# A recommendation tower on one core: class 0's sums by half-partition matmuls, and three more fields by one-hots

**Profiler page.** The page is one execution under the profiler, slowest core; times in us unless marked ns, Lnnn a source line. Parts: engine busy times, 40 slices in busy tenths (PEclk is TensorE's granted clock), DMA queues, the critical chain, the costliest instruction groups (busy, mean ns, idle before and its releaser), DMA issues.

```text
span 252.6 us, 6252 instructions
## 1 busy us (share of the span) xinstructions
PE 235.3 (93%) x2491; PEld 218.2 (86%) x2491; DVE 151.5 (60%) x428; ACT 131.2 (52%) x267; POOL 160.5 (64%) x168
## 2 busy tenths in 40 slices
PE   0599989899896999999999999999999999999995
PEld 0266557898796999999999999999999999999994
DVE  7969799999999273942770493179048407901001
ACT  0277754568255507634963574496358448635121
POOL 5777778787777777777777777777777773000000
PEclk9999999999999999999999999999999999999999
DMA  5981003743611300311222031112213121210200
GB/s 116 343 226 34 13 13 76 212 129 71 182 36 48 74 17 16 75 48 23 51 41 58 13 76 40 35 32 55 54 16 72 27 43 18 52 38 7 59 3 1
DMA packets 14800, 16.07 MB, mean 64 GB/s; under 512 B 4908, under 2 KB 12640, under 8 KB 14777
## 3 DMA queue, kind: packets, MB, share of 16 engines
q1 hardware_dynamic: 9625, 13.10, 19.3%
q0 software_dynamic: 5152, 2.65, 6.8%
HBM read 10.05 MB, written 0.00 MB: 40 GB/s over the span
## 4 chain that ended last, share of the span: by engine, by line
PE 83%; DVE 5%; DMA 4%; ACT 4%; issue 2%; SPq 1%; DVEq 0%
PE banks L816 36%; PE banks L824 21%; PE banks L802 6%; PE banks L885 5%; PE banks L863 4%; PE banks L853 3%; PE banks L854 2%; ACT wr_mem L1078 2%; DMA sums<-sums 2%; DMA dense_sb<-in_dense_t 2%; DVE u_mem L651 2%; DVE wr_mem L519 2%; PE banks L785 1%; PE banks L845 1%; DVE one_hot L519 1%
## 5 line engine op out<-in xcount | busy, mean ns | idle before, releaser
L446 POOL DMA_INDIRECT rows<-in_tbl,idx x161 | 158.9, 987 | 49.9 <-issue 48.8
L816 PE MATMUL banks<-blocks,pairs 128*123 128x108 f32 (+1 forms) x1024 | 93.1, 250 | 3.2 <-issue 2.2
L816 PEld LDWEIGHTS banks<-blocks,pairs 128*123 128x123 f32 (+1 forms) x1024 | 91.5, 168 | 4.2 <-issue 2.9
L1024 ACT ACTIVATE sums<-banks 123x432 f32<-123x432 f32 (+2 forms) x104 | 55.5, 538 | 42.5 <-PE banks L816 40.1
L824 PE MATMUL banks<-sums,wr_mem 115*128 115x128 f32 (+3 forms) x496 | 58.7, 276 | 1.0 <-ACT wr_mem L1078 0.8
L824 PEld LDWEIGHTS banks<-sums,wr_mem 115*128 115x128 f32 (+3 forms) x496 | 56.7, 192 | 1.6 <-ACT wr_mem L1078 1.0
L1004 ACT ACTIVATE blocks<-feats 32x640 f32<-32x640 f32 (+1 forms) x64 | 36.3, 567 | 6.3 <-DVE banks L535 5.6
L647 DVE TENSOR_TENSOR h_sb<-banks,h_dense 128x512 f32<-128x512 f32 x7 | 4.8, 691 | 55.9 <-PE banks L854 55.9
L552 DVE TENSOR_TENSOR pairs<-banks,feats 128x512 f32<-128x512 f32 (+3 forms) x32 | 33.7, 1052 | 0.0
L546 DVE TENSOR_TENSOR pairs<-banks,feats 128x128 f32<-128x128 f32 (+8 forms) x116 | 30.5, 327 | 0.1
L533 DVE STREAM_TRANSPOSE feats<-rows 128x192 f32<-128x192 f32 (+3 forms) x27 | 14.6, 539 | 11.0 <-DMA rows<-in_tbl,idx 11.0
(11 more groups left out here) (73 smaller groups left out, 190.9 us busy)
## 6 DMA issues: line engine op xcount, KB each, us to landing
rows<-in_tbl,idx POOLq DMA_INDIRECT x161, 2.4
sums<-sums SPq DMA_DIRECT2D x8, 216.0 KB
hot_idx<-in_hot_ids SPq DMA_DIRECT2D x4, 320.0 KB, 7.0
hot_tables<-in_tbl SPq DMA_DIRECT2D x8, 125.0 KB
sums<-sums SPq DMA_DIRECT2D x8, 120.0 KB
wr_mem<-in_w_t SPq DMA_DIRECT2D x1, 896.0 KB, 8.7
wr_mem<-in_w_t SPq DMA_DIRECT2D x1, 768.0 KB, 6.8
sums<-sums SPq DMA_DIRECT2D x8, 90.0 KB
```

Source lines behind the costliest of these rows:

```text
L446: pool.indirect_dma_start(rows[t % 2][:, f * K:(f + 1) * K], None, tables[f], bass.IndirectOffsetOnAxis(ap=idx[t % 2][:, f:f + 1], axis=0) ...
L816: last = pe.matmul(banks[0:ROWS[c], RING[k % 3], (r - r0) * width:(r - r0 + 1) * width], pairs[c][:, r, :], blocks[:, r, :, COL0[c]:COL0[c ...
L1024: act.activation(sums[0:ROWS[c], UNIT0[c]:UNIT0[c] + COLS[c], r0 * Q:(r0 + n) * Q].rearrange("w c (r q) -> w c r q", q=Q), banks[0:ROWS[c] ...
```

**Old kernel.**

| what | value |
|---|---|
| median of 3 runs | 255.07 us (254.5 to 256.25) |
| the profiled execution, its own time | 254.39 us |
| its span in the trace | 252.6 us |
| TensorE matmuls busy | 235.3 us, 93% |
| TensorE weight loads busy | 218.2 us, 86% |
| VectorE busy | 151.5 us, 60% |
| ScalarE busy | 131.2 us, 52% |
| GpSimd busy | 160.5 us, 64% |
| granted TensorE clock | full, in all 40 slices |

**Computes.**

```python
# 1,024 samples, 26 embedding fields of 32 numbers, 16 dense features, all float32
def _cin_layer(x_prev, x0, W, b):
    return jnp.einsum('bik,bjk,hij->bhk', x_prev, x0, W) + b[None, :, None]
e = jnp.stack([tbl_f[ids[:, f]] for each field f], axis=1)      # tables of 1,000 to 125,000 rows
x1 = _cin_layer(e, e, W1, b1)                                    # 128 outputs
x2 = _cin_layer(x1, e, W2, b2)                                   # 128 outputs
z = jnp.sum(jnp.concatenate([x1, x2], axis=1), axis=-1)
h = jnp.concatenate([z, dense_ctx], axis=1)
h = jnp.maximum(h @ W_top1 + b_top1, 0.0)
h = jnp.maximum(h @ W_top2 + b_top2, 0.0)
y = h @ W_top3
```

**Patch.** Class 0's sums are made by four matmuls for each row r: two halves of the 128 partitions (two samples each) by two halves of the pairs (64 and 59), each of 54 columns; the two partition halves go to two different banks. The program's order of a tile's batch samples changes with it. Eight rows r share a fill of two banks, so that class 0 has four fills and four drains in place of eight, and other work stands between the fills (the bursts). Fields 8, 9 and 10, of 1,250 rows, are no longer gathered from tiles 4, 5 and 6 on; their features are made for all later tiles at once by one-hot matmuls in tiles 2, 3 and 4. The transposes of the last group of fields come after the class 1 pairs. Hidden2 goes ahead of z2_first, and hot(2) ahead of the first z2_first. The hardware loops over tiles are written out on every engine.

```diff
-HOT_BANKS = (6, 7, 6, 7)
+HOT_BANKS = (7, 6, 5, 5)
...
+WARM_FROM = (4, 5, 6)
+WARM = range(M0, M0 + len(WARM_FROM))
+WARM_CHUNKS = 10
+WARM_BANK = 5
...
+def late_fields(t, n):
+    if n == 0:
+        return range(HOT_EARLY if t == HOT0 else M0, M0)
+    return range(GROUPS[n].start + (warm_at(t) if n == 1 else 0), GROUPS[n].stop)
+def late_total(t, n):
+    return 16 * sum(len(late_fields(u, n)) for u in range(HOT0, t + 1) if u % 2 == t % 2)
...
-FILLS = [(1, r0, min(7, R - r0)) for r0 in range(0, R, 7)] + [(0, r0, 4) for r0 in range(0, R, 4)]
+HALVES, HALF_ROWS = 2, 64
+QH, PH = Q // HALVES, P // HALVES
+FILLS = [(1, r0, min(7, R - r0)) for r0 in range(0, R, 7)] + [(0, r0, 8) for r0 in range(0, R, 8)]
+FILL_BANKS = (2, 3, 4, 5, 2, 4, 2, 4, 2)
 P2_FILLS = sum(c for c, _, _ in FILLS)
 
-H1_AT, H1_KEPT_AT = P2_FILLS + 3, P2_FILLS + 5
+FILL_AFTER = (0, 0, 0, 0, 1, 4, 5, 6, 7)
...
+        def fill_by_half(k):
+            c, _, n = FILLS[k]
+            return banks[0:ROWS[c], FILL_BANKS[k], 0:n * Q * COLS[c]].rearrange(
+                "w (h r q c) -> w r h q c", h=HALVES, q=QH, c=COLS[c])
...
+            def load_warm_ids(i):
+                if i == WARM[2]:
+                    sp.wait_ge(warm_ready, 1)
+                else:
+                    sp.wait_ge(hot_ready, (6 + i - M0 + 1) * HOT_PARTS)
+                n = Q * hot_n(i)
+                sp.dma_start(warm_slots[i - M0][:, 0:n],
+                             hot_ids[:, HOT_AT[i]:HOT_AT[i] + n].broadcast_to([P, n])).then_inc(warm_ids_loaded[i - M0], 16)
+            def load_warm_tables():
+                sp.dma_start(warm_row_sb[:, :], warm_row).then_inc(warm_row_loaded, 16)
+                sp.wait_ge(turn_made, TURNS)
+                for i in WARM:
+                    size = tables[i].shape[0] // WARM_CHUNKS
+                    sp.dma_start(warm_tables[0:size, i - M0, :, :],
+                                 tables[i].rearrange("(p c) k -> p c k", c=WARM_CHUNKS)).then_inc(warm_tables_loaded, 16)
...
+                    for f in late_fields(t, n) if late else fields:
...
+            def make_warm(i):
+                dve.wait_ge(warm_ids_loaded[i - M0], 16)
+                if i == WARM[0]:
+                    dve.wait_ge(warm_row_loaded, 16)
+                    dve.wait_ge(hot_made, (U_HOT + 1) * HOT_PARTS)
+                else:
+                    dve.wait_ge(warm_made, i - M0)
+                size = tables[i].shape[0] // WARM_CHUNKS
+                for c in range(WARM_CHUNKS):
+                    last = dve.tensor_scalar(warm_one_hot(i, c), warm_slots[i - M0][0:size, 0:Q * hot_n(i)],
+                                             warm_row_sb[0:size, c:c + 1], None, ALU.is_equal)
+                last.then_inc(warm_ready, 1)
...
             def late_tile(g, t, first=False):
                 feats_free(g, t)
-                n = HOT_EARLY if first else SS
+                n = HOT_EARLY if first else SS + warm_at(t)
+                if warm_at(t):
+                    dve.wait_ge(warm_kept, warm_at(t))
                 hot = hot_feats[:, 0:n, bass.ds(g * (2 * R) + (t - HOT0) * R, R)]
                 dve.tensor_copy(feats[:, :, 0:n].rearrange("p r f -> p f r"), hot)
                 last = dve.tensor_copy(feats_ps[:, 0:n, :], hot)
                 if first:
-                    transpose(g, t, 0, late=True, first=HOT_EARLY)
+                    transpose(g, t, 0, late=True)
                 else:
                     last.then_inc(feats_made[0], 1)
-                for n in LATE:
-                    transpose(g, t, n, late=True)
+                transpose(g, t, 1, late=True)
+                transpose(g, t, 2, late=True)
                 pairs_free(g, t, 1)
                 feats_there(g, t, 1)
                 rows_of_m()
+                transpose(g, t, 3, late=True)
                 pairs_free(g, t, 0)
                 feats_there(g, t, 3)
                 rows_of_s()
...
-            late_tile(0, HOT0, first=True)
-            add_dense(0, 1)
-            with dve.Fori(HOT0 // 2, LOOPS) as g:
-                for t in (1, 2):
-                    late_tile(g, t)
-                    add_dense(g, t - 1)
-            late_tile(*LAST)
-            add_dense(LOOPS, 0)
+            for t in range(HOT0, TILES):
+                late_tile(0, t, first=(t == HOT0))
+                if t - HOT0 < len(WARM):
+                    make_warm(WARM[t - HOT0])
+                add_dense(0, t - 1)
...
-                if k >= len(RING):
-                    pe.wait_ge(bank_drained, fill(g, t, k - 2))
-                width = COLS[c] * Q
+                if FILL_AFTER[k]:
+                    pe.wait_ge(bank_drained, fill(g, t, FILL_AFTER[k]))
+                cols = slice(COL0[c], COL0[c] + COLS[c])
                 for r in range(r0, r0 + n):
-                    last = pe.matmul(banks[0:ROWS[c], RING[k % 3], (r - r0) * width:(r - r0 + 1) * width],
-                                     pairs[c][:, r, :], blocks[:, r, :, COL0[c]:COL0[c] + COLS[c]],
-                                     start=True, stop=True)
+                    if c:
+                        last = pe.matmul(fill_by_half(k)[:, r - r0], pairs[c][:, r, :],
+                                         blocks[:, r, :, cols].rearrange("p (h q) c -> p h q c", h=HALVES),
+                                         start=True, stop=True)
+                        continue
+                    for w0 in range(0, ROWS[c], HALF_ROWS):
+                        ws = slice(w0, min(w0 + HALF_ROWS, ROWS[c]))
+                        for h in range(HALVES):
+                            half = slice(h * PH, (h + 1) * PH)
+                            last = pe.matmul(banks[ws, FILL_BANKS[k] + h,
+                                                   (r - r0) * (QH * COLS[c]):(r - r0 + 1) * (QH * COLS[c])],
+                                             pairs[c][half, r, ws], blocks[half, r, h * QH:(h + 1) * QH, cols],
+                                             start=True, stop=True)
                 last.then_inc(bank_filled, 1)
...
-            def hidden1(g, t):
+            def hidden1(g, t, first=False):
                 pe.wait_ge(z_kept, g * 2 + (t + 1))
+                if not first:
+                    pe.wait_ge(h2_kept, g * 2 + t)
                 for m in range(TOP1 // P):
                     ms = slice(m * P, (m + 1) * P)
                     pe.matmul(h1_ps[:, m, :], wt1_z[:, 0, ms], z_sb[:, 0, :], start=True, stop=False)
                     last = pe.matmul(h1_ps[:, m, :], wt1_z[:, 1, ms], z_sb[:, 1, :], start=False, stop=True)
                 last.then_inc(h1_made, 1)
 
-            def hidden2(g, t, first=False):
+            def hidden2(g, t):
...
+            def warm(i):
+                pe.wait_ge(warm_tables_loaded, 16 * len(WARM))
+                pe.wait_ge(warm_ready, i - M0 + 1)
+                size = tables[i].shape[0] // WARM_CHUNKS
+                for c in range(WARM_CHUNKS):
+                    for q in range(Q):
+                        last = pe.matmul(warm_ps(i)[q * K:(q + 1) * K, :], warm_tables[0:size, i - M0, c, :],
+                                         warm_one_hot(i, c, range(q, q + 1)),
+                                         start=(c == 0), stop=(c == WARM_CHUNKS - 1))
+                last.then_inc(warm_made, 1)
             def tile(g, t, first=False):
-                for k in range(P2_FILLS):
+                if first:
+                    pe.wait_ge(hot_kept, len(HOT_GROUPS) - 1)
+                for k in range(P2_FILLS + 1):
+                    if FILL_BANKS[k] == WARM_BANK and HOT0 < t <= HOT0 + len(WARM):
+                        pe.wait_ge(warm_kept, t - HOT0)
                     sums_fill(g, t, k)
                 if not first:
                     z2_last(g, t - 1)
                     z1(g, t - 1, z_ps[:, 0, :]).then_inc(z_made, 1)
-                for k in range(P2_FILLS, len(FILLS)):
-                    sums_fill(g, t, k)
-                    if k == H1_AT:
-                        if first:
-                            pe.wait_ge(hot_kept, len(HOT_GROUPS) - 1)
-                        hidden1(g, t - 1)
-                        if first:
-                            hot(len(HOT_GROUPS) - 1)
+                sums_fill(g, t, P2_FILLS + 1)
+                hidden1(g, t - 1, first)
+                sums_fill(g, t, P2_FILLS + 2)
                 z2_packed(g, t)
-                z2_first(g, t)
+                sums_fill(g, t, P2_FILLS + 3)
+                if first:
+                    z2_first(g, t)
+                    hot(len(HOT_GROUPS) - 1)
+                hidden2(g, t - 1)
                 if first:
                     pe.wait_ge(hot_kept, len(HOT_GROUPS))
-                hidden2(g, t - 1, first)
+                else:
+                    z2_first(g, t)
+                if HOT0 <= t < HOT0 + len(WARM):
+                    warm(WARM[t - HOT0])
...
             pe.wait_ge(turn_kept, TURNS)
+            hot(2)
+            pe.wait_ge(hot_kept, 2)
```

(183 more changed lines are left out.)

**Forecast.** The prediction took TensorE to bound the steady part, filled with matmuls; 5 x 1.2 us over the steady tiles, 2 us ahead and 1 us in the last tile, about 9 us, gave 246.5 us, range 240 to 257 us.

**Outcome.** New time over old: 1.0301, so slower.

The changed kernel is slower: 1.0301 times the kernel before, with a 95% interval of 1.0209 to 1.0394. The median of its four runs is 264.78 us beside 254.78 us; two of the four were disturbed, a slower state that some executions fall into, and the ratio rests on the other two, 261.89 and 263.54 us, as the ratios and medians of the experiments rest on undisturbed executions alone. The profiled execution took 261.89 us, with a span of 260.1 us (252.6 before).

The account below looks back on a forecast made before the run.

Parts of the forecast that it names:

- sum of 9 us: Whole kernel: 5 x 1.2 us over the steady tiles, 2 us ahead of them, 1 us in the last tile, about 9 us.
- 2 us of gain ahead of the steady tiles: Before the steady tiles: 2 us saved, one of the three terms of the 9 us.
- The 6 us over the steady tiles: Steady tiles: 5 x 1.2 us saved, with tiles of about 21 us, nearly 22 before the gathers are relieved.
- The 1 us in the last tile: Last tile: 1 us saved, the last term of the 9 us.
- The way to the other side: Class 0: quarters no faster than 37 ns, 9.4 us a tile, kernel about 276 us; slower by over 1% had chance 0.18.
- the size of class 0: Class 0's sums: overlapping quarters take 15 to 20 ns a record, 4 to 5 us a tile, 2 to 3 us less.
- a tile of about 21 us: Steady part, one class 1 burst to the next: about 21 us, from 22.41 us; nearly 22 before the gathers are relieved.
- The one-hots of the three 1,250-row fields: New one-hot matmuls on TensorE: cost about 5 us in all, partly inside waits.
- the gathers come next: GpSimd next after TensorE: 18 gathers a tile, 22.4 us, ending at 211.2 us; nine removed gathers free 11.2 us.

**Why the prediction was wrong.**

**The main cause.** The change moves the one-hot matmuls of small fields 5 to 7 in tile 1 from the middle of class 0 to behind z2_first. That alone, put into the kernel before, took it from 254.84 to 262.76 us; taken back alone in the changed kernel, it brought that kernel to 254.91 us, no different from before. The mechanism is in the trace: VectorE writes field 7's one-hots over field 5's and waited 15.4 us in its program for TensorE to read them (6.5 us before); tile 2's features and pairs stand behind that write in VectorE's program, and ScalarE's columns wait for the features; TensorE, which had not paused there before, then waited 6.4 us and ran tile 2's first burst at a granted clock of 0.50, 5.44 us where the same burst of tile 5 took 3.94 us. Tile 1 went from 26.19 to 33.99 us. Some 1.4 us of that are not the move's: class 1 of tile 1, ahead of the moved block, also ran at 0.50 in this execution and took 5.37 us, where it took 3.98 us with the order put back. (With the new one-hots left out as well, it took 5.43 us, and the kernel was still no slower than before, so this is not the loss.) Tile 2 does not even read the moved fields' one-hots, which serve tiles 3 to 7; it is only the order of VectorE's program, and its wait for all four groups of small fields, that put tile 2 behind them. Whether another order of that program removes the loss was not tried.

**The step that failed.** The prediction's sum of 9 us had 2 us of gain ahead of the steady tiles. It gave no working for them and did not follow the order of the first tile through; the diff shows the move in plain sight. Measured, tile 1 begins 1.2 us sooner, but tile 2 begins 6.6 us later. The other two terms did not come either. The 6 us over the steady tiles (5 x 1.2 us): tiles 2 to 6 took 113.2 us and not 112.3, and 112.7 us, still no gain, with the moved block put back. The 1 us in the last tile: it measured 0.05 us. The way to the other side that the prediction named, quarter matmuls that issue no faster than the old one-hots, was not the one that came: it was priced at 276 us, and the quarters were quick.

**What was right: the size of class 0.** Estimated at 15 to 20 ns a record and 4 to 5 us a tile, it measured 4.46 us, 17.4 ns for each of 256 records. The four quarters do overlap. The Trainium skill, "TensorE: Matmul & The Clock Gate", section "Wait — 56ns, not 53.3ns?", gives a floor of about 25 ns between the starts of two matmuls; the section does not speak of quarters of the array, and here the pitch over whole bursts of quarter matmuls is lower; for them the measurement decides.

**What was right only in part: a tile of about 21 us.** The prediction had a tile of 22.41 us fall to about 21. The tiles of the changed kernel without new one-hots (5 and 6) take 21.50 us, 0.91 us less than before, of 2.40 us saved in the bursts. The rest went into the pieces around them. Class 1 with the wait for its drains takes 4.70 us, where it took 4.32. Z2_last with z1 takes 3.54 us and not 3.40, hidden1 1.98 and not 1.80, hidden2 1.98 and not 1.79, the rest of z2 1.31 + 3.13 = 4.44 us and not 4.26, and TensorE waits 0.42 us for columns. These sum to 1.49 us, and 2.40 - 1.49 = 0.91 us. All four of the full-array pieces follow a quarter burst now, and each is 0.14 to 0.19 us longer. The first two records of hidden1 take 0.42 us after a quarter burst; they took 0.24 us after full-array matmuls (a line of the chain of before: `183.89 0.24 PE banks L853 x2`). The Trainium skill, "TensorEngine Tiling (Array Packing)", section "Key Properties", says that a change of the tiling mode drains the engine; that 0.18 us agrees with it.

**What was too low: the new one-hots.** The one-hots of the three 1,250-row fields were said to cost about 5 us, partly inside waits; yet the prediction itself had the steady tile filled with matmuls, so that there was no wait to hide them in, and its sum shows no term for them. They took 2.32, 1.94 and 1.41 us in tiles 2 to 4, 5.67 us in all, and nearly all of it came on TensorE's path: without them the changed kernel took 1.0094 times the time of before (257.5 us) instead of 1.0301 times. With the small fields' order put back, the five tiles 2 to 6 take 112.7 us with the new one-hots and 111.3 us without, 112.3 us before: about what the quarter matmuls gave, the one-hots took.

**What was right: the gathers come next.** The prediction put GpSimd's gathers next behind TensorE. With both the order put back and the new one-hots left out, the kernel took 253.7 us, 0.7% less than before by the ratio; its tiles go from 21.5 to 23 us, the first long one with a wait of 1.94 us for columns and the next with 1.6 us of a lower clock after it, and the chain of waits runs through the gathers, which end at 211.3 us as they did before the change. With the order put back and the one-hots in, the gathers end at 200.7 us, and TensorE has 5.67 us more to do. Either price eats most of the gain: with the one-hots in, the change in a good order was worth nothing (254.91 us), and without them 0.7%. Whether an order exists in which both gains are kept was not tried. The written-out loops, the later transposes and hidden2's new place were not tried alone; they are all in the run that came out 0.7% faster, so they can't be the loss.

**What to carry to other kernels.**

When a diff moves a block of work on the bounding engine, follow who waits for its output and who waits for its inputs to be free, in the first and last iterations as well as in the steady one: here a block that took 6.7 to 6.9 us at either place was worth 8 us by its place. A buffer that one engine refills only after another has read it puts everything later in the first engine's program behind that read, even work that needs neither. When the engine that binds gets faster by a little, look at the next engine's pace first, and if work is taken from that engine and given to the one that binds, put its cost into the sum.

**What the runs showed of the hardware that was not expected.**

Quarter-array float32 matmuls, 64 partitions by 64 or 59 columns with 54 moving columns, run at 17.4 ns a record over bursts of 64, each record with a weight load of its own. A pause of TensorE can cost more than its length: after 6.4 us of idling the clock was granted at 0.50 and the next burst took 1.5 us more. Shorter pauses did it too, but not each time. After 2.39 us ahead of tile 1 the clock was granted at 0.50 in the changed kernel (class 1 took 5.37 us there), and after a wait of 1.94 us late in the run without the move and the new one-hots at 0.52 (5.61 us and not 4.01); after 2.24 us in the kernel before and 2.39 us with the order put back it stayed at 1.00 (3.98 us for that burst with the order put back).
